# Sum of squares summed behind the fifth chunk of x, and y split ahead of the preceding image's rows in the last image

### What is the reference?

```python
# x: (16, 1024, 32, 32) fp32; Wt, Wp, Wg: (512, 1024); Wz: (1024, 512)
t = einsum('oc,bchw->bohw', Wt, x)
p = einsum('oc,bchw->bohw', Wp, x)
g = einsum('oc,bchw->bohw', Wg, x)
# per image: att[k] = sum over all elements of alpha_k * p**k * g,  k = 0, 1, 2
# per image: y = sum over k of att[k] * alpha_k * t**k
y = rbf_kernel(t, p, g)
z = einsum('oc,bchw->bohw', Wz, y)
mu  = mean(z, axis=(1, 2, 3));  var = mean((z - mu)**2, axis=(1, 2, 3))
out = (z - mu) * rsqrt(var + 1e-5) * gn_w + gn_b + x
```

### What was edited?

In `t_group` the small matmul on the sum of squares goes behind chunk k = 4 in place of k = 5, in every image but the first. In the last image ACT casts block 2 of y ahead of the first four rows of the preceding image, and DVE splits it ahead of the variance and those rows. In the last image's loop ACT casts the next block of y (4, 5, 6) ahead of one row of the preceding image, where the row was ahead of the cast.

```diff
--- before.py
+++ after.py
@@ -466,7 +466,7 @@
                             mm.then_inc(t_done, 1)
                     if k % 2 == 1 and k < KX - 1:
                         mm.then_inc(x_used, 1)
-                    if squares_bank is not None and k == 5:
+                    if squares_bank is not None and k == 4:
                         stat_squares(b - 1, squares_bank)
                     if mean_bank is not None and k == 2:
                         stat_mean(b - 1, mean_bank)
@@ -793,14 +793,15 @@
                 if first:
                     az_split(z21_raw, 3)
                     az_split(z22_raw, 4)
-                if not last:
+                if last:
+                    y_split(b, 2, odd)
+                else:
                     split_x(b + 1, 0, 0)
                 if not first:
                     finish(b - 1, 0, 4)
 
                 t_to_u(b, 1, odd)
                 if last:
-                    y_split(b, 2, odd)
                     copy_z1(b, odd)
                     y_split(b, 1, odd)
                     y_split(b, 3, odd)
@@ -820,9 +821,11 @@
                 for j in range(3, STAGES):
                     if not last and j < 5:
                         split_x(b + 1, 1, j - 3)
-                    if not (last and j == 3):
+                    if not last:
                         y_split(b, j, odd)
-                    if last:
+                    else:
+                        if j + 1 < STAGES:
+                            y_split(b, j + 1, odd)
                         finish(b - 1, j + 1, j + 2)
                     if j in (5, 6):
                         squares(b, 2, (2 * j - 10, 2 * j - 9))
@@ -1223,6 +1226,9 @@
                     az_split(z21_raw, 3)
                     az_split(z22_raw, 4)
                 else:
+                    if last:
+                        for k in range(KZ):
+                            y_split(b, 2, k, odd)
                     variance(b - 1, odd)
                     scale(b - 1, 0, 2)
                 if not last:
@@ -1235,8 +1241,6 @@
                 u_to_w(b, 1, odd)
 
                 if last:
-                    for k in range(KZ):
-                        y_split(b, 2, k, odd)
                     mean_sum(b)
                     dve.wait_ge(w_ready, SET * (2 * b + 2))
                     dve.wait_ge(y_lo_ready, KZ * (STAGES * b + 2))
```

### What does the profiler show before the change?

The page is one execution under the profiler, slowest core; times in us unless marked ns, Lnnn a source line. Parts: engine busy times, 40 slices in busy tenths (PEclk is TensorE's granted clock), DMA queues, the critical chain, the costliest instruction groups (busy, mean ns, idle before and its releaser), DMA issues.

```text
span 2603.0 us, 34963 instructions
## 1 busy us (share of the span) xinstructions
PE 2553.6 (98%) x11170; PEld 2093.8 (80%) x11170; DVE 1811.1 (70%) x2781; ACT 1049.1 (40%) x1795; POOL 632.0 (24%) x420
## 2 busy tenths in 40 slices
PE   8999999999999999999999999999999999999995
PEld 6888888888888888888888888888888878888884
DVE  8877667777666777766857666676666756676667
ACT  4222222222222222223445455455545455455554
POOL 2433223334222443321102220122102221122202
PEclk9999999999999999999999999999999999999998
DMA  4211211111111111112424533355334543355344
GB/s 146 81 47 51 65 56 56 50 47 48 64 64 48 64 48 48 48 65 81 154 82 170 194 138 132 132 183 179 130 114 163 194 144 132 131 178 178 130 146 162
DMA packets 111931, 282.66 MB, mean 109 GB/s; under 512 B 7872, under 2 KB 7872, under 8 KB 111808
## 3 DMA queue, kind: packets, MB, share of 16 engines
q1 hardware_dynamic: 94528, 218.13, 25.4%
q10 hardware_dynamic: 17280, 62.92, 6.0%
HBM read 213.92 MB, written 67.11 MB: 108 GB/s over the span
## 4 chain that ended last, share of the span: by engine, by line
PE 85%; DVE 6%; ACT 4%; issue 2%; ACTq 1%; POOL 1%; DMA 0%; SPq 0%; DVEq 0%; POOLq 0%
PE bank_a L391 15%; PE bank_a L393 14%; PE bank_a L392 14%; PE bank_b L391 14%; PE bank_b L393 14%; PE bank_b L392 14%; ACT fin L740 2%; DVE fin L1140 2%; DVE x_lo L1001 1%; ACTq L742 1%; ACT x_hi L665 1%; DVE split_b L869 1%; DVE flat_t L887 1%; DVE split_a L856 1%; ACT y_raw L682 0%
## 5 line engine op out<-in xcount | busy, mean ns | idle before, releaser
L869 DVE TENSOR_TENSOR split_b<-flat_t,split_b 128x512 fp32r<-128x512 f32 x448 | 407.6, 917 | 331.5 <-ACT split_b L588 331.3
L588 ACT CAST split_b<-flat_t 128x512 fp32r<-128x512 f32 x448 | 279.1, 623 | 863.6 <-PE bank_b L393 424.1
L1319 POOL TENSOR_TENSOR flat_t<-flat_t 128x512 f32<-128x512 f32 x248 | 402.8, 1645 | 779.4 <-DVE split_b L869 742.9
L391 PE MATMUL bank_a<-split_b,split_a 128*128 128x512 f32 x768 | 300.8, 392 | 6.4 <-DVE split_b L869 5.7
L391 PE MATMUL bank_b<-split_b,split_a 128*128 128x512 f32 x768 | 300.9, 392 | 2.6 <-DVE split_a L856 2.1
L392 PE MATMUL bank_b<-split_b,split_a 128*128 128x512 f32 x768 | 299.6, 390 | 0.0
L392 PE MATMUL bank_a<-split_b,split_a 128*128 128x512 f32 x768 | 299.6, 390 | 0.0
L393 PE MATMUL bank_b<-split_b,split_a 128*128 128x512 f32 x768 | 299.4, 390 | 0.0
L393 PE MATMUL bank_a<-split_b,split_a 128*128 128x512 f32 x768 | 299.3, 390 | 0.0
L1001 DVE TENSOR_TENSOR x_lo<-x_raw,x_hi 128x1024 fp32r<-128x1024 f32 x128 | 178.3, 1393 | 150.5 <-ACT x_hi L665 150.3
L1347 POOL TENSOR_TENSOR y_raw<-y_raw 128x512 f32<-128x512 f32 x120 | 199.5, 1693 | 311.2 <-DVE y_raw L1009 248.5
(11 more groups left out here) (143 smaller groups left out, 5013.2 us busy)
## 6 DMA issues: line engine op xcount, KB each, us to landing
x_raw<-in_x_dram SPq DMA_DIRECT2D x132, 512.0 KB, 4.0
flat_t<-in_x_dram SPq DMA_DIRECT2D x61, 1024.0 KB, 4.9
fin<-in_x_dram SPq DMA_DIRECT2D x120, 512.0 KB, 4.9
out_dram<-fin ACTq DMA_DIRECT2D x116, 512.0 KB, 3.0
flat_t<-in_x_dram SPq DMA_DIRECT2D x4, 512.0 KB, 9.0
flat_t<-in_wpg_t_dram SPq DMA_DIRECT2D x4, 512.0 KB, 9.8
z_sb<-in_wt_t_dram SPq DMA_DIRECT2D x4, 512.0 KB, 5.0
z_sb<-in_wz_t_dram SPq DMA_DIRECT2D x4, 512.0 KB, 6.6
```

Source lines behind the costliest of these rows:

```text
L391: nc.tensor.matmul(bank, hi_w, hi_x, start=first, stop=False, skip_group_check=resumed)
L588: nc.scalar.copy(b_hi[:, k, :], flat_t[:, 4 * B_FROM[j] + k, :]).then_inc(b_hi_ready, 1)
L869: nc.vector.tensor_tensor(b_lo[:, k, :], flat_t[:, 4 * B_FROM[j] + k, :], b_hi[:, k, :].bitcast(FP32), ALU.subtract).then_inc(b_lo_ready, 1)
L1319: nc.gpsimd.tensor_tensor(d, i0, i1, op).then_inc(b_summed, 1)
```

### How long did it take before?

| what | value |
|---|---|
| time, median of 3 runs | 2605.84 us (2605.53 to 2608.23) |
| profiled execution: its own time | 2605.14 us |
| profiled execution: span | 2603.0 us |
| PE busy | 2553.6 us (98%), 11170 matmuls |
| DVE busy | 1811.1 us (70%) |
| ACT busy | 1049.1 us (40%) |
| POOL busy | 632.0 us (24%) |
| PE's share of the chain that ended last | 85% |

### What was predicted before the run?

The prediction took PE to bound the second half, with ACT's squares limiting the last image's end. From 2605.8 us it subtracted 11.3 us of bank waits and 9.8 us in the last image: 2584.7 us, predicted 2585, range 2580 to 2592.

### Did it help?

Faster: a run takes 1.2% less time than it did.

| what | before | after |
|---|---|---|
| median | 2605.78 us (2605.53 to 2608.23, 4 runs) | 2575.85 us (2575.38 to 2576.47, 4 runs) |
| ratio to before | 1 | 0.9883, 95% interval 0.9866 to 0.9900 |
| profiled execution: its own time | 2605.14 us | 2575.58 us |
| profiled execution: span | 2603.0 us | 2573.0 us |

The account below looks back on a forecast made before the run.

Parts of the forecast that it names:

- What bounds the second half: Second half of the kernel: PE runs matmul behind matmul outside its listed waits, so what counts is which waits go.
- The rows on ACT start late because of the small matmul: Images 1 to 14: one chunk earlier is about 2.7 us, of which about 1.9 us reaches u_to_w; longest wait 1.1 us.
- All 11.3 us go: Images 1 to 14: PE's 14 listed bank waits before the next t group, 11.3 us in all, vanish.
- PE could end the last image 14.7 us earlier: Last image: PE's waits for blocks 2, 4 and 6 and the slow matmuls go, so PE could end 14.7 us earlier.
- The three waits: Last image: PE waits 2.4 us for block 2 and 7.8 us for blocks 4 and 6, casts standing behind rows.
- The matmuls at half pace: Last image, after the waits for blocks 4 and 6: some 12 matmuls each at 0.43 us, not 0.23, about 4.5 us more.
- ACT's ten squares behind the last row: End of last image: ACT's 10 squares of about 0.82 us become the limit, so only 9.8 us reach the end.
- The way to the slower side: Looped images: squares not split in time, PE stalls about 2 us in each of 15, near 2612 us; slower chance 0.02.

### Why the forecast had the place right and the size wrong

The main cause of the outcome: in each of 14 images PE stopped ahead of a t group because ACT finished four rows of the preceding image before it formed u from the banks of t, which frees them. The sum of squares one chunk earlier starts those rows earlier. With that line alone the kernel took 2582.4 us, where the kernel before took 2606.9 us beside it, and with one row put behind u on ACT and the sum left where it was, 2586.7 us. The rest of the gain is the last image's order, 2595.8 us when made alone.

- **What bounds the second half: PE, which outside its listed waits runs matmul behind matmul.** PE was the right engine: after the change it is busy for 1146.5 of 1146.5 us in the 14 images. But it did not run unbroken outside the listed waits before; the third point has the size.
- **The rows on ACT start late because of the small matmul, and about 1.9 us of the 2.7 us reach u, more than the longest wait.** Right: u came 1.9 us earlier against PE, and no bank wait is left. The cast of the next x was then the limit: the first row started right behind it on ACT.
- **"All 11.3 us go", and they are the gain of images 1 to 14.** This is the step that failed. They all went, but these images became 20.6 us shorter. The forecast took the list of waits for the whole cost.
  - By the spacing of the matmuls the same stops cost 13.6 us, because the list counts idle time only from the modelled end of the matmul ahead, 0.39 us behind its start, while unbroken matmuls start 0.227 us apart.
  - The 14 restarts behind the stops cost 2.3 us more.
  - At the last pair of chunks of the same t group 4.3 us were lost, in gaps too short to be listed, and 4.0 of them went.
  - Small gaps elsewhere in the images make the other 0.7 us.

  That the short gaps were waits for the low part of x is shown by a kernel that only put its split ahead of a row: none of the 4.3 us were left. It gained only 2.1 us, as PE then waited 2.4 us in all at block 2 of z. Why the gaps also go with the earlier sum is seen in order only. In one image, counted from PE's entry into the t group, the low part of x was ready at 16.79 us before and at 16.31 us after, and PE, unbroken, reaches it at 16.45 us. Ahead of it in DVE's order stands the scaling of a row. It took 1.27 us after instead of 2.31 and started 0.54 us later against PE's entry, which gives the 0.5 us. POOL's differences of y were done 1.7 us sooner against PE, and the row no longer ran beside them. That the row was shorter for this reason was not tried.
- **PE could end the last image 14.7 us earlier.** Right: counted from PE's place at the small matmul on the squares, its last matmul on z came 15.0 us earlier (58.6 us before, 43.6 after). Two of the terms were off and offset each other. The three waits cost 10.7 us start to start instead of the listed 10.2. The matmuls at half pace cost about 4.2 us instead of 4.5, as only 7 of them, not 12, followed the second 3.9 us wait. They went with the waits.
- **ACT's ten squares behind the last row cap that at 9.8 us.** Right: 10.3 us. The last row started 40.5 us behind that place, where about 40.9 was worked out, and the squares then ran without a pause while PE waited 6.9 us.
- **The way to the slower side, PE stalling at the earlier place.** It did not happen. DVE had the squares split 2.7 to 4.0 us before PE reached them in each of these 15 images. The price given for this way, 2612 us, does not come out of its terms either: 15 stalls of 2 us, with 11.3 us of waits gone and no gain in the last image, would be 2605.8 + 30 - 11.3 = 2624.5 us.

The profile of before held a warning against the sum, in the period of one image, 83.36 us. Of its 362 matmuls 360 are large and start 0.2268 us apart when unbroken, 81.6 us; the two small ones add some 0.13 us each. That makes 81.9 us, so 1.5 us per image were being lost, about 20.6 us in 14 images. The Trainium skill, "Perfetto Trace Analysis", section "Identifying the Most-Contended Engine", says that the busy share of matmuls is not a good measure of how close a kernel is to its roofline. The trace agrees in this: the 14 images had 1155.0 us of PE busy time before and 1146.5 us after for the same matmuls.

### What carries over to other kernels?

On an engine whose work overlaps, price a repeated stall by start-to-start spacing or by the period of the loop against its unbroken pace, not by the listed idle time; here the list showed 11.3 of 20.6 us. When an engine in program order does both output work and the step that frees another engine's banks, moving the output behind that step (one row, 20.1 us) or starting it earlier (one chunk, 24.4 us with the last image's share) are two ways to most of the same gain. At the end of a program ask what ends last once the waits are gone: PE came 15.0 us earlier and only 10.3 us reached the end.

### What did the runs show of the hardware?

- A pause of 1.1 to 1.5 us start to start, with the clock granted at 1.00 throughout, is followed by matmuls about 0.34 and 0.23 us apart before the spacing is 0.227 us again. Over 14 pauses, the shortest 0.7 us, this came to 2.3 us, 0.17 us each.
- The clock was granted at 0.50 behind pauses of 3.9 us, but not for the same time: in the kernel before, 11 matmuls were slow behind the first and 7 behind the second, and with the earlier sum alone 12 and 11. Behind the pause of 2.4 us it stayed at 1.00 in the kernel before and in the one with a row behind u, and fell to 0.50 for 7 matmuls in the one with x split ahead of a row, though PE's order there was the same. So such a pause has no single price here, and the last image differed by up to 1.5 us between profiles for this alone.
- Scaling the fifth row (128x1024) on DVE took 2.31 us before, where POOL still formed differences of y for the first 1.2 us of it, and 1.27 us after, when POOL had ended; so in each of the 14 images. The forecast had no term for this.
